# First inputs of a two-layer transformer loaded and used in four pieces, and the last stage's weights and first rows loaded during attention

## The chip, the cores and the metric

The kernel is one program for one core of a Trainium2 chip. A core has a matrix engine (TensorE, PE in the profile, with its weight loads as PEld), VectorE (DVE), ScalarE (ACT), GpSimd (POOL) and SyncE (SP). Here SP only waits, signals and issues transfers; ACT issues a few transfers as well. The metric is the device time of one execution in microseconds (us).

## The reference

Inputs are 4 sequences of 1,024 tokens of width 512 in float32, 4,096 rows in all. Two layers follow each other, each an attention part and a feed-forward part, each with a residual and a layer norm.

```python
x = layernorm(x + L0_attn(x))   # v = x Wv.T, q = x Wq.T, state[t] = lam * state[t-1] + v[t]
                                # y = layernorm(q * state) * ln_w + ln_b; (y * silu(x Wg.T)) Wo.T
x = layernorm(x + L0_ffn(x))    # fp8-rounded weights with scales, 1536 hidden: (silu(x G) * (x U)) Dn
x = layernorm(x + L1_attn(x))   # 16 heads of 32, softmax attention, q k v o with low-rank updates
x = layernorm(x + L1_ffn(x))    # ternary weights, 1408 hidden: (sigmoid(x W1.T) * (x W2.T)) W3.T
```

## The kernel before

The kernel runs four stages one after the other: `retention_phase` (first attention), `ffn_phase` with tag `ffn0_`, `attention_phase` (second attention) and `ffn_phase` with tag `ffn1_`, called by `ternary_ffn_stage`. Each stage is a block with one instruction stream for each engine, tied by semaphores. All engines meet between stages, after the stage's last stores have landed. Rows pass from stage to stage through the DRAM tensors `between`.

**Products in parts.** A float32 operand is split into a high part, a copy on ScalarE, and a low part, a subtraction on VectorE. Three products (high-high, high-low, low-high) or two are summed.

**First stage.** It takes 8 chunks of 512 tokens. For chunk 0, SP issues these transfers in this order: `Wv` whole into `w_raw` half 0 (L465), the transposed input of the chunk whole into `x_t` (L471), `Wq` into `w_raw` half 1 (L465), six transfers of short vectors (L479, L483), the rows `x_tok` (L524), then `Wg` and `Wo` (L465), each of which waits until the half of `w_raw` that it takes has been split. Then come the fp8 pieces, more short vectors and chunk 1's `x_t` and `x_tok`. ScalarE makes the high parts of `Wv`, `x_t` and `Wq` (L594, L600), the decay column (L665), and the high parts of `Wg` and `Wo`. VectorE makes the low parts in the order `Wv`, `x`, `Wq`, `Wg`, `Wo` (L681, L685) and only then scans chunk 0 (L738). TensorE runs `step` for chunk 0: the values (L874, 48 products), the queries (L883, 48), the transposes of the scanned state (L928, 16, behind all four scans), then the gate (L874 again, 48). ScalarE copies the queries (L613), makes the gates (L638) and then makes chunk 1's `x_hi` (L600); VectorE makes its `x_lo`, and TensorE goes on with chunk 1.

**Feed-forward stages.** Weights stay in SBUF, and 512-token chunks pass. `turn` transposes the chunk's rows on TensorE (L1330), ScalarE and VectorE split them (L1152, L1199), and `project` makes the gate and up tiles (L1349). In `ffn0_` the rows of the first two chunks are already in SBUF (`carried`), so SP only signals them (L1080). In `ffn1_` SP loads chunk 0's rows first (L1082), and then the weights in four pieces of two, three, three and three hidden tiles: ACT issues the first gate and up pieces (L1061, L1062), SP the rest (L1066 for `w3`). Chunk 1's rows come last in SP's queue. `project` and `down` wait for each piece at its first tile.

**Attention.** It runs 16 steps, four groups of heads for each of four sequences. `stack_step` (L1657) loads the stacked queries and keys of the next step on SP. In the last sequence SP reaches, after the loads for the last step, `load_skip` (L1644), which loads the rows for the residual; POOL adds the bias to them in the last step (L1753). The projections for the last step are made one step ahead, and the q, k and v weights in `kept`, the split input and the buffers `qk_hi` and `qk_lo` are not read after that.

Of the kernel before, what the change touches and what calls it, by code (L numbers as in the profile page):

```python
# [14 lines left out]
P = 128  # L15
D = 512
# [331 lines left out]
def retention_phase(nc, x_rows, x_turned, x_out, ident, weights, beta, ln_w, ln_b, kept, fp8_sources, fp8_targets,  # L348
# [14 lines left out]
    with ExitStack() as stack:  # L363
# [15 lines left out]
        x_t = sbuf("x_t", [P, KT, CHUNK])  # L379
# [4 lines left out]
        q_kept = sbuf("q_kept", [P, TT, D])  # L384
        y = sbuf("y", [P, TT, D])
# [23 lines left out]
        w_loaded = (sem("w_loaded0"), sem("w_loaded1"))  # L409
        w_hi_made, w_split = sem("w_hi_made"), sem("w_split")  # L410
# [50 lines left out]
        def _(sp):  # L461
            def load_weight(w):

                need(sp, w_split, w - 1)
                sp.dma_start(w_raw[:, w % 2], weights[w].rearrange("(t p) h -> p t h", p=P)  # L465
                             ).then_inc(w_loaded[w % 2], 16)

            def load_turned(c):

                need(sp, x_split, c)  # L470
                sp.dma_start(x_t[:], x_turned[:, bass.ds(c * CHUNK, CHUNK)].rearrange("(t p) n -> p t n", p=P)  # L471
                             ).then_inc(x_t_loaded, 16)

            load_weight(WV)
            load_turned(0)
# [43 lines left out]
            def step(i, c, u, front_only):  # L519
# [5 lines left out]
                if isinstance(c, int) and c == 0:  # L525
                    load_weight(WG)
                    load_weight(WO)
                    sp.wait_ge(w_split, 4)
# [62 lines left out]
        def _(act):  # L591
            def weight_high(w):
                act.wait_ge(w_loaded[w % 2], 16 * (w // 2 + 1))
                nc.scalar.copy(w_hi(w), w_raw[:, w % 2]).then_inc(w_hi_made, 1)  # L594

            def x_high(c):
                act.wait_ge(x_t_loaded, 16 * (c + 1))

                need(act, g_ready, c * KT)
                nc.scalar.copy(x_hi[:], x_t[:]).then_inc(x_hi_made, 1)  # L600
# [60 lines left out]
            weight_high(WV)  # L661
            x_high(0)
# [15 lines left out]
        def _(dve):  # L678
            def weight_low(w):
                dve.wait_ge(w_hi_made, w + 1)  # L680
                nc.vector.tensor_tensor(w_lo(w), w_raw[:, w % 2], w_hi(w), ALU.subtract).then_inc(w_split, 1)  # L681

            def x_low(c):
                dve.wait_ge(x_hi_made, c + 1)
                nc.vector.tensor_tensor(x_lo[:], x_t[:], x_hi[:], ALU.subtract).then_inc(x_split, 1)  # L685
# [152 lines left out]
            weight_low(WV)  # L838
            x_low(0)
# [25 lines left out]
        def _(pe):  # L865
# [12 lines left out]

            def to_tokens(which, parts, t, done):
# [24 lines left out]
            def first_use(w, c):  # L904

                if isinstance(c, int) and c == 0:
                    pe.wait_ge(w_split, w + 1)

            def step(i, c, u, front_only):
                pe.wait_ge(x_split, c + 1)  # L910
                first_use(WV, c)
                for k in range(KT):

                    need(pe, gate_made, (c - 1) * KT + k + 1)
                    to_channels(WV, k, v_ready)
# [45 lines left out]
def ffn_phase(nc, tag, x_in, x_out, ident, w_gate, w_up, w_down, hidden_tiles,  # L961
              gate_function, gate_scale, up_scale, down_scale, hidden_type, weight_sources, beside=None, carried=None, lora=None):
# [1370 lines left out]
```

## Time and profile before

| | us |
|---|---|
| median of 3 runs | 2865.61 (2863.93 to 2867.01) |
| profiled execution, its own time | 2865.91 |
| its span, first to last instruction | 2864.1 |
| PE busy in the span | 2648.5 (92%) |
| DVE busy | 1587.8 (55%) |
| ACT busy | 1129.0 (39%) |
| POOL busy | 959.3 (33%) |

A row of a timeline gives the start, the length, the engine, the code line, the operation, the tiles written and read, the count and, in brackets, how long the engine had been idle and what released it. The mean granted clock of TensorE over the span is 0.971 of full speed; 1.00 is 2.4 GHz and 0.50 is 1.2 GHz.

### The profile page before, as it was taken

The numbers are of one execution on the slowest core, as the hardware profiler recorded it, in microseconds if no ns is written. First come the engines' busy times: TensorE is split into PE (matmuls) and PEld (weight loads), VectorE is DVE, ScalarE is ACT, GpSimd is POOL, SyncE is SP. The second block draws the span as 40 slices with busy tenths as digits, with TensorE's granted clock in tenths as the row PEclk, the third lists the DMA queues.
The fourth block names the chain that finished last, engine by engine and source line by source line (L and its number), as shares of the span: only waits on it lengthen the run. The fifth ranks groups of instructions, "written<-read, shape, count | busy, mean of one in ns | idle before, by whom it ended". The sixth has DMA issues, their size and how long they took to land. (4 is left out here: it accounts for less than half of the span.)

```text
span 2864.1 us, 36501 instructions
## 1 busy us (share of the span) xinstructions
PE 2648.5 (92%) x13043; PEld 1252.0 (44%) x13043; DVE 1587.8 (55%) x2104; ACT 1129.0 (39%) x1832; POOL 959.3 (33%) x544
## 2 busy tenths in 40 slices
PE   7999979999999689999999999999998877999998
PEld 5888855555555422232333223332322223444443
DVE  4788855444467655565566556665565522444343
ACT  2323222222222215665546645566555632222221
POOL 0000000000000116777667766667666760000000
PEclk9999989999999879999999999999999998999999
DMA  4133352100013130212122210213012003001100
GB/s 158 59 136 112 118 203 88 33 30 30 30 63 124 61 88 13 73 46 84 34 64 75 74 46 23 82 46 96 23 60 63 27 1 119 30 30 42 46 30 30
DMA packets 106720, 185.56 MB, mean 65 GB/s; under 512 B 12736, under 2 KB 29248, under 8 KB 106176
## 3 DMA queue, kind: packets, MB, share of 16 engines
q1 hardware_dynamic: 101952, 178.17, 19.0%
q10 hardware_dynamic: 4608, 5.31, 0.6%
q8 instruction: 93, 1.52, 0.2%
q14 instruction: 67, 0.55, 0.1%
HBM read 113.86 MB, written 69.34 MB: 64 GB/s over the span
## 5 line engine op out<-in xcount | busy, mean ns | idle before, releaser
L1835 ACT ACTIVATE att_probs<-att_score_ps,att_exp_scale 128x512 f32<-128x512 f32 x1024 | 644.7, 684 | 482.8 <-PE att_score_ps L2096 468.7
L1933 DVE TENSOR_REDUCE att_row_max<-att_max_ps 128x1 f32<-128x1024 f32 x512 | 608.9, 1219 | 294.0 <-PE att_max_ps L2079 292.8
L1735 POOL TENSOR_TENSOR att_prob_sums<-att_prob_sums,att_probs 128x1024 f32<-128x1024 f32 x256 | 598.9, 2355 | 55.0 <-ACT att_probs L1835 53.6
L2096 PE MATMUL att_score_ps<-att_queries,att_keys 98*128 98x512 f16 x1024 | 328.9, 390 | 52.3 <-ACT att_probs L1835 41.6
L1137 POOL TENSOR_TENSOR ffn_var_eps<-ffn_moments,ffn_eps 128x4 f32<-128x4 f32 x16 | 5.2, 324 | 1021.7 <-DVE ffn_moments L1245 1021.7
L2079 PE MATMUL att_max_ps<-att_keys,att_queries 96*128 96x512 f16 x1024 | 312.8, 395 | 27.2 <-DVE att_row_max L1933 14.1
L2109 PE MATMUL att_mix_ps<-att_probs,att_v 128*32 128x512 f32 x2048 | 274.6, 620 | 2.1 <-DVE att_z L1965 2.0
L2096 PEld LDWEIGHTS att_score_ps<-att_queries,att_keys 98*128 98x128 f16 x1024 | 81.0, 98 | 383.7 <-ACT att_probs L1835 235.1
L1731 POOL TENSOR_TENSOR att_prob_sums<-att_probs 128x1024 f32<-128x1024 f32 x64 | 149.9, 2357 | 292.9 <-ACT att_probs L1835 292.9
L1170 ACT ACTIVATE ffn_gated<-ffn_gate_ps,gate_scale 128x512 f32<-128x512 f32 x96 | 66.1, 688 | 400.0 <-PE ffn_up_ps L1349 397.1
L1279 DVE TENSOR_TENSOR ffn_hidden<-ffn_up_ps,ffn_gated 128x512 f32<-128x512 f32 x88 | 60.7, 690 | 258.8 <-ACT ffn_gated L1170 258.8
L1282 DVE SCALAR_TENSOR_TENSOR ffn_hidden<-ffn_up_ps,up_scale,ffn_gated 128x512 f32<-128x512 f32 x96 | 71.9, 749 | 222.9 <-ACT ffn_gated L1170 222.3
L1170 ACT ACTIVATE ffn_gated<-ffn_gate_ps 128x512 f32<-128x512 f32 x88 | 52.5, 597 | 347.2 <-PE ffn_up_ps L1349 347.2
L2079 PEld LDWEIGHTS att_max_ps<-att_keys,att_queries 96*128 96x128 f16 x1024 | 94.5, 99 | 172.3 <-DVE att_row_max L1933 57.5
L1363 PE MATMUL ffn_down_ps<-w_down,ffn_hid_hi 128*128 128x512 f32 x384 | 166.3, 433 | 0.0
L2045 PE MATMUL att_fill_ps<-att_x_hi,kept 128*128 128x512 f16 x448 | 154.4, 379 | 10.3 <-DVE att_sums_turned L1944 10.3
L1363 PE MATMUL ffn_down_ps<-w_down,ffn_hid_lo 128*128 128x512 f32 x384 | 151.8, 395 | 0.0
L1349 PE MATMUL ffn_gate_ps<-ffn_x_hi,w_gate_up 128*128 128x512 f16 x384 | 147.3, 384 | 1.4 <-DVE ffn_x_lo L1199 1.4
L1349 PE MATMUL ffn_gate_ps<-ffn_x_lo,w_gate_up 128*128 128x512 f16 x384 | 146.5, 382 | 0.0
L1349 PE MATMUL ffn_up_ps<-ffn_x_hi,w_gate_up 128*128 128x512 f16 x384 | 145.8, 380 | 0.0
L1349 PE MATMUL ffn_up_ps<-ffn_x_lo,w_gate_up 128*128 128x512 f16 x384 | 145.8, 380 | 0.0
L1349 PE MATMUL ffn_gate_ps<-ffn_x_hi,w 128*128 128x512 f16 x352 | 133.4, 379 | 1.5 <-DVE ffn_x_lo L1199 1.5
(213 smaller groups left out, 4484.2 us busy)
## 6 DMA issues: line engine op xcount, KB each, us to landing
rows<-after_stage SPq DMA_DIRECT2D x24, 1024.0 KB, 8.6
att_queries<-att_query_rows SPq DMA_DIRECT2D x32, 384.0 KB, 4.9
att_keys<-att_key_rows SPq DMA_DIRECT2D x32, 384.0 KB, 6.1
ret_x_t<-in_L_attn_x_T SPq DMA_DIRECT2D x8, 1024.0 KB, 7.5
ret_x_tok<-in_L_attn_x SPq DMA_DIRECT2D x8, 1024.0 KB, 5.5
after_stage<-kept SPq DMA_DIRECT2D x8, 1024.0 KB, 4.4
after_stage<-ffn_total SPq DMA_DIRECT2D x8, 1024.0 KB, 5.2
att_query_rows<-att_qk_hi SPq DMA_DIRECT2D x32, 256.0 KB
```

Source lines behind the costliest of these rows:

```text
L1170: nc.scalar.activation(gated[:, (u * HT + j) % 2], gate_ps[:, tile_slot(last and u == 1, u, j)], gate_function, scale=scale).then_inc(gate ...
L1282: nc.vector.scalar_tensor_tensor(out=hidden[:, m], in0=up_ps[:, up_slot], scalar=up_scale[:, j:j + 1], in1=gated[:, m], op0=ALU.mult, op1= ...
L1349: last = nc.tensor.matmul(bank[:, tile_slot(final, u, j)], weight[:, k, j * P:(j + 1) * P], part[:, u, k], start=(k == 0 and part is x_hi) ...
L1363: last = nc.tensor.matmul(down_ps[:, t], part[:, j % RING, t * P:(t + 1) * P], w_down[:, j], start=(j == 0 and part is hid_hi), stop=(j == ...
L1731: nc.gpsimd.tensor_tensor(sums, probs[:, 0, heads], probs[:, 1, heads], ALU.add).then_inc(pooled, 1)
L1735: nc.gpsimd.tensor_tensor(sums, sums, probs[:, kt % RING, heads], ALU.add).then_inc(pooled, 1)
L1835: nc.scalar.activation(probs[:, kt % RING, PAIR * pair + i], score_ps[:, i], ACT.Exp, scale=exp_scale[:, 0:1]).then_inc(exp_made, 1)
L1933: nc.vector.tensor_reduce(row_max[:, t:t + 1], max_ps[:, t % 2], AX.XY, ALU.max, negate=True).then_inc(maxed, 1)
L2045: last = nc.tensor.matmul(bank, w_parts[a][:, which, k, group * P:(group + 1) * P], x_parts[c][:, k, half * CHUNK:(half + 1) * CHUNK], sta ...
L2079: last = nc.tensor.matmul(max_ps[:, t % 2, kh], queries[0:3 * HEAD, parity, j, qt * P:(qt + 1) * P], keys[0:3 * HEAD, parity, j, kh * CHUN ...
L2096: nc.tensor.matmul(score_ps[:, i], keys[:, g % 2, j, kt * P:(kt + 1) * P], queries[:, g % 2, j, half * CHUNK:(half + 1) * CHUNK], start=Tr ...
L2109: last = nc.tensor.matmul(mix_ps[j * HEAD:(j + 1) * HEAD, :], v[:, kt, (G_HEADS * g + j) * HEAD:(G_HEADS * g + j + 1) * HEAD], probs[:, kt ...
```

## The change

Three things change.

- **First stage.** `Wv` and chunk 0's `x_t` arrive in four pieces each, one for each 128 rows that the products contract over, issued in pairs by SP: eight transfers instead of two. ScalarE and VectorE split piece by piece, and a new `first_values` runs the 48 value products with the piece as the outer loop: 12 products for each piece, into four banks, behind that piece's splits. The other chunks are as before. The load of `Wg`, which waited for `Wv`'s split, now waits for all eight splits (`first_split`); `Wo` waits for `Wq`'s split as before, under a shifted count. The other counts shift by one as well.
- **Attention to last stage.** In the last sequence, after the loads for the last step and ahead of `load_skip`, SP issues four transfers: `w1`, `w2` and `w3` whole (1,408 KB each) and chunk 0's rows (1,024 KB). `ffn1_` then has no weight loads and no waits for pieces, and SP signals chunk 0's rows instead of loading them. Chunk 1's rows are loaded at the start of the stage.
- **Homes.** To make that possible, buffers that were allocated by stage become two lasting ones, `turned` (16 KB in each of 128 partitions) and `small` (8 KB), which stages reuse; `w1` and `w2` go over `kept`, `w3` over `turned`, the rows over `small`.

```diff
@@ retention_phase
-        x_t = sbuf("x_t", [P, KT, CHUNK])
+        x_t = turned[:, 0:2 * KT * CHUNK].bitcast(F32).rearrange("p (k n) -> p k n", k=KT)
...
             def load_weight(w):
-                need(sp, w_split, w - 1)
+                if w == WG:
+                    sp.wait_ge(first_split, 2 * KT)
+                need(sp, w_split, w - 2)
...
-            load_weight(WV)
-            load_turned(0)
+            for k in range(KT):
+                rows = slice(k * P, (k + 1) * P)
+                sp.dma_start(w_raw[:, 0, k], weights[WV][rows, :]).then_inc(first_loaded[k], 16)
+                sp.dma_start(x_t[:, k], x_turned[rows, 0:CHUNK]).then_inc(first_loaded[k], 16)
             load_weight(WQ)
...
-            weight_high(WV)
-            x_high(0)
+            for k in range(KT):
+                act.wait_ge(first_loaded[k], 32)
+                nc.scalar.copy(w_hi(WV)[:, k], w_raw[:, 0, k]).then_inc(first_hi_made, 1)
+                nc.scalar.copy(x_hi[:, k], x_t[:, k]).then_inc(first_hi_made, 1)
             weight_high(WQ)
...
-            weight_low(WV)
-            x_low(0)
+            for k in range(KT):
+                dve.wait_ge(first_hi_made, 2 * k + 1)
+                nc.vector.tensor_tensor(w_lo(WV)[:, k], w_raw[:, 0, k], w_hi(WV)[:, k], ALU.subtract
+                                        ).then_inc(first_split, 1)
+                dve.wait_ge(first_hi_made, 2 * k + 2)
+                nc.vector.tensor_tensor(x_lo[:, k], x_t[:, k], x_hi[:, k], ALU.subtract).then_inc(first_split, 1)
...
+            def first_values():
+
+                for k in range(KT):
+                    pe.wait_ge(first_split, 2 * k + 2)
+                    for k_out in range(KT):
+                        for n, (a, b) in enumerate(PRODUCTS):
+                            last = nc.tensor.matmul(chan_ps[:, k_out], w_parts[a](WV)[:, k, k_out * P:(k_out + 1) * P],
+                                                    (x_hi, x_lo)[b][:, k], start=(k == 0 and n == 0),
+                                                    stop=(k == KT - 1 and n == 2))
+                        if k == KT - 1:
+                            last.then_inc(v_ready, 1)
@@ ffn_phase
-                    if carried is not None and first:
+                    if first and u < carried:
                         sp.sem_inc(x_loaded[u], 16)
                     else:
-                        sp.dma_start(x_tok[:, u], tokens_of(x_in, c)).then_inc(x_loaded[u], 16)
-                    if first and u == 0:
-                        for n in range(len(weight_sources)):
-                            if n > 0:
-                                load_pair(sp, n)
-                            load_down(sp, n)
+                        sp.dma_start(x_tok[u], tokens_of(x_in, c)).then_inc(x_loaded[u], 16)
...
-            if weight_sources:
-                load_pair(act, 0)
             high_parts(0, 0)
@@ attention_phase
+                    if is_last(b) and g == GROUPS - 2:
+                        sp.wait_ge(qk_ready, 4 * STEPS)
+                        sp.wait_ge(v_ready, BATCH * TILES)
+                        sp.wait_ge(stored[0], 2 * 16)
+                        for target, source in next_loads:
+                            sp.dma_start(target, source).then_inc(next_loaded, 16)
                     if g == GROUPS - 1:
                         for u in range(HALVES):
                             load_skip(b, u)
...
+            sp.wait_ge(next_loaded, 16 * len(next_loads))
@@ build
+        w1, w2 = [kept[:, n * 2 * KT * D:(n + 1) * 2 * KT * D].bitcast(F16)[:, 0:wide] for n in range(2)]
+        w3 = turned[:, 0:wide]
+        first_rows = small.bitcast(F32).rearrange("p (t d) -> p t d", t=TT)
...
+                        [(w1, ternary[0]), (w2, ternary[1]), (w3, ternary[2]), (first_rows, tokens_of(between[2], 0))])
```

## Rows read from the trace of the kernel before

**Rows 1.** The page: busy time of each engine, share of the span and instructions.

```profile
PE 2648.5 (92%) x13043; PEld 1252.0 (44%) x13043; DVE 1587.8 (55%) x2104; ACT 1129.0 (39%) x1832; POOL 959.3 (33%) x544
```

**Rows 2.** Timeline of 0 to 30 us: what leads to TensorE's start.

```profile
2.45 0.49 SPq L471 DMA_DIRECT2D ret_x_t<-in_L_attn_x_T  x1
...
7.72 1.90 ACT L594 CAST w_down<-rows 128x2048 fp32r<-128x2048 f32 x1 [4.48 <-DMA rows<-in_L_attn_Wv]
...
10.35 1.90 ACT L600 CAST ret_x_hi<-ret_x_t 128x2048 fp32r<-128x2048 f32 x1 [0.72 <-DMA ret_x_t<-in_L_attn_x_T]
11.97 3.31 SPq L465 DMA_DIRECT2D rows<-in_L_attn_Wg  x1
...
14.63 0.80 PE L874 MATMUL ret_chan_ps<-ret_x_hi,w_down 128*128 128x512 f32 x1 [14.63 <-DVE ret_x_lo L685]
...
27.37 0.39 PE L883 MATMUL ret_tok_ps<-w_down,ret_x_hi 128*128 128x512 f32 x1
```

**Rows 3.** Timeline of 26 to 62 us: the chain of `Wo`, and TensorE after it.

```profile
26.36 1.91 ACT L594 CAST ret_o_hi<-rows 128x2048 fp32r<-128x2048 f32 x1 [0.66 <-DMA rows<-in_L_attn_Wo]
...
30.52 4.55 DVE L738 TENSOR_TENSOR_SCAN kept<-ret_decay,ret_chan_ps 128x512 f32<-128x512 f32 x4
...
38.26 1.91 PE L928 MATMUL ret_tok_ps<-ident,kept 128*128 128x128 f32 x16
39.92 0.48 PE L874 MATMUL ret_chan_ps<-ret_x_hi,w_down 128*128 128x512 f32 x1
...
55.87 0.78 PE L874 MATMUL ret_chan_ps<-ret_x_hi,w_down 128*128 128x512 f32 x1 [4.80 <-DVE ret_x_lo L685]
```

**Rows 4.** Stretches at the start: busy (count) by engine, PE clock, DMA share, GB/s.

```profile
10.00:12.00 2.00, 0.00 (x0) 0.00 (x0) 1.95 (x1) 1.65 (x1) 0.00 (x0) 1.00 1.04 398
12.00:14.00 2.00, 0.00 (x0) 0.00 (x0) 1.72 (x1) 1.16 (x2) 0.00 (x0) 1.00 0.20 40
```

**Rows 5.** DMA issues of 0 to 14 us: count, size, us from issue to landing.

```profile
ret_x_tok<-in_L_attn_x SPq DMA_DIRECT2D x1, 1024.0 KB, 13.0
```

**Rows 6.** Splits of 128x512 tiles, timeline of 80 to 90 us.

```profile
82.71 2.20 ACT L631 CAST ret_z_hi<-ret_z 128x512 fp32r<-128x512 f32 x4
...
85.88 2.49 DVE L777 TENSOR_TENSOR ret_z_lo<-ret_z,ret_z_hi 128x512 fp32r<-128x512 f32 x4
```

**Rows 7.** Timeline of attention's end and the last stage's start.

```profile
2371.72 0.38 SPq L1082 DMA_DIRECT2D ffn_x_tok<-after_stage  x1
...
2377.65 1.11 PE L1330 MATMUL ffn_gate_ps<-ident,ffn_x_tok 128*128 128x128 f32 x4 [18.95 <-DMA ffn_x_tok<-after_stage]
...
2382.47 0.39 PE L1349 MATMUL ffn_gate_ps<-ffn_x_hi,w 128*128 128x512 f16 x1 [1.54 <-DVE ffn_x_lo L1199]
```

**Rows 8.** The same place in stretches, columns as in rows 4.

```profile
2377.70:2381.00 3.30, 3.23 (x16) 3.00 (x16) 1.38 (x2) 1.66 (x4) 0.00 (x0) 0.59 1.12 334
...
2386.00:2390.00 4.00, 4.00 (x20) 1.80 (x19) 0.69 (x1) 1.01 (x2) 0.00 (x0) 1.00 1.07 360
```

**Rows 9.** DMA issues of the last stage's weights, columns as in rows 5.

```profile
w<-ternary_w SPq DMA_DIRECT2D x9, 384.0 KB, 8.6
```

**Rows 10.** Timeline of `ffn0_`'s start, whose rows are already in SBUF.

```profile
422.03 1.12 PE L1330 MATMUL ffn_gate_ps<-ident,rows 128*128 128x128 f32 x4 [12.62 <-SPq L1080]
...
427.11 0.61 PE L1349 MATMUL ffn_gate_ps<-ffn_x_hi,w_gate_up 128*128 128x512 f16 x1 [1.40 <-DVE ffn_x_lo L1199]
...
431.35 0.40 PE L1349 MATMUL ffn_up_ps<-ffn_x_hi,w_gate_up 128*128 128x512 f16 x1
```

**Rows 11.** A shorter idle stretch of TensorE, timeline of attention.

```profile
1707.69 0.79 PE L2096 MATMUL att_score_ps<-att_queries,att_keys 98*128 98x512 f16 x2 [2.44 <-issue]
```

**Rows 12.** Granted clock behind it, columns as in rows 4.

```profile
1708.00:1709.00 1.00, 1.00 (x6) 0.20 (x8) 0.00 (x0) 0.70 (x2) 0.00 (x0) 0.50 0.70 236
```

**Rows 13.** Timeline of the last two attention steps: PE and POOL.

```profile
2216.86 1.89 PE L2079 MATMUL att_max_ps<-att_keys,att_queries 96*128 96x512 f16 x4 [5.42 <-DMA att_keys<-att_key_rows]
...
2302.09 4.99 POOL L1753 TENSOR_TENSOR rows<-rows,att_bias_rows 128x512 f32<-128x512 f32 x4
```

More of the change, by code:

```diff
@@ L409, in retention_phase @@
         w_loaded = (sem("w_loaded0"), sem("w_loaded1"))
+        first_loaded = [sem("first_loaded%d" % k) for k in range(KT)]
+        first_hi_made, first_split = sem("first_hi_made"), sem("first_split")
         w_hi_made, w_split = sem("w_hi_made"), sem("w_split")
@@ L527, in step @@
                     load_weight(WO)
[L528 removed]
+                    sp.wait_ge(w_split, 3)
                     load_fp8(0)
@@ L906, in first_use @@
                 if isinstance(c, int) and c == 0:
-                    pe.wait_ge(w_split, w + 1)
+                    pe.wait_ge(w_split, w)
             def step(i, c, u, front_only):
[L910 to L915, printed above, removed]
+                if is_at(c, (0,)):
+                    first_values()
+                else:
+                    pe.wait_ge(x_split, c)
+                    for k in range(KT):
+                        need(pe, gate_made, (c - 1) * KT + k + 1)
+                        to_channels(WV, k, v_ready)
                 first_use(WQ, c)
@@ L981, in ffn_phase, with home @@
     with ExitStack() as stack:
[L982 to L987 removed]
+        def home(given, name, shape, dtype):
+            return given if given is not None else stack.enter_context(nc.sbuf_tensor(tag + name, shape, dtype))[:]
+        splits = home(split_home, "splits", [P, 4 * KT * CHUNK], F16).rearrange("p (a u k n) -> p a u k n", a=2, u=2, k=KT)
+        x_hi, x_lo = splits[:, 0], splits[:, 1]
+        products = home(hidden_home, "products", [P, 4 * CHUNK], F32).rearrange("p (a m n) -> p a m n", a=2, m=2)
+        gated, hidden = products[:, 0], products[:, 1]
         hid_hi = stack.enter_context(nc.sbuf_tensor(tag + "hid_hi", [P, RING, CHUNK], hidden_type))
@@ L1339, in project @@
                     pe.wait_ge(split, (c + 1) * KT)
[L1340 to L1343 removed]
+                for weight, bank, taken in ((w_gate, gate_ps, gate_made), (w_up, up_ps, hidden_made)):
                     if j >= 2:
@@ L1355, in down @@
                 pe.wait_ge(hid_lo_made, c * HT + j + 1)
-                if isinstance(c, int) and c == 0 and piece_at(j) is not None:
-                    pe.wait_ge(down_loaded[piece_at(j)], 16)
                 for t in range(TT):
@@ L1394, in _, with attention_phase @@
             over_pairs(pe, pair)
-def attention_phase(nc, x_in, x_out, ident, ones, w_hi, w_lo, bias_cols, biases, inverse, exp_scale, out_scale, x_tok):
+def attention_phase(nc, x_in, x_out, ident, ones, w_hi, w_lo, bias_cols, biases, inverse, exp_scale, out_scale, x_tok, turned,
+                    small, next_loads):
     tag = "att_"
@@ L1555, in attention_phase @@
         bias_rows = sbuf("bias_rows", [P, 2, D])
-        x_hi = sbuf("x_hi", [P, KT, SEQ], F16)
-        x_lo = sbuf("x_lo", [P, KT, SEQ], F16)
+        splits = turned.rearrange("p (a k n) -> p a k n", a=2, k=KT)
+        x_hi, x_lo = splits[:, 0], splits[:, 1]
         v = sbuf("v", [P, KEY_TILES, D])
```

100 lines of the change are left out of this document (39 added, 61 removed).

## Prediction

> **What bounds the kernel now.** I read the page first: TensorE is busy for 92% of the span [rows 1], so an edit is worth what it takes out of TensorE's idle stretches or adds to them. Then I listed who TensorE waits for. Both parts of the change sit at such a wait: the start, where it does nothing until 14.63 us [rows 2], and the step from attention to the last stage, where it stands still for 18.95 us [rows 7]. The chain of work that ended last covers only the final 10 us here, so each stage's chain has to be followed in the timeline.
>
> At the start the reader is to see two chains. One is `Wv` and `x_t`: they land at 7.7 and 10.35 us, are split, and let TensorE begin [rows 2]. The other is the transfer queue: `Wo` lands at about 26.3, its high part takes until 28.3, its low part until 30.6, and only then does VectorE begin the four scans, which end at 30.52 + 4.55 = 35.07 [rows 3]. TensorE needs those scans for the transposes at 38.26, and comes to them by its own work only 3.2 us after they are done.
>
> At the end of attention, the barrier falls at 2371.7: SP issues chunk 0's rows then, and TensorE's first transpose follows at 2377.65 [rows 7]. The weights that `ffn1_` loads at the same time hold nothing up: the first projection waits 1.54 us, for VectorE's split [rows 7].
>
> **First stage, what moves.** TensorE's start. One megabyte lands each 10.35 - 7.7 = 2.65 us when transfers follow each other [rows 2], so a pair of pieces (512 KB) takes 1.3 us; the first pair lands near 7.7 - 1.3 = 6.3 us, the last still at 10.35. SP's eight issues at 0.49 us each [rows 2] finish near 6, ahead of the transfers. A piece is two high parts of 2.20/4 = 0.55 us on ScalarE and a last low part of 2.49/4 = 0.62 on VectorE [rows 6]: 6.3 + 1.1 + 0.6 = 8.0 us for TensorE's first product instead of 14.63, and 12.1 for the last piece. Twelve products are the work of a quarter of 27.37 - 14.63 = 12.74 us [rows 2], so no later piece is waited for. The values end at 8.0 + 12.7 = 20.7, the queries 38.26 - 27.37 = 10.9 us later [rows 2, 3], at 31.6. `Wq` isn't late: it landed 2.65 us behind `x_t` and still comes third in the queue.
>
> **What stops it.** The scans. VectorE makes `Wg`'s and `Wo`'s low parts ahead of them, and neither arrives earlier. `Wg` now waits for the eighth split, at 12.2 us, as against an issue at 11.97 before [rows 2]; `Wo` waits for `Wq`'s split, as before. Both stand in a queue that is late anyway: the DMA engines moved 398 GB/s until 12 us and 40 GB/s for the next two, while the short vectors went through [rows 4], and `x_tok`, ahead of `Wg`, took 13.0 us to land, although a megabyte moves in 2.65 [rows 5]. So I leave the end of the scans at 35.07. The transposes start at 35.1, a gain of 38.26 - 35.1 = 3.1 us out of the 6.6 by which TensorE began earlier.
>
> The other 3.5 us become a new idle stretch from 31.6 to 35.1, and it has a price. After 2.44 us of idling TensorE ran at half the granted clock [rows 11, 12], and after 4.80 us too: the products at 55.87 [rows 3] are of that kind. Sixteen transposes took 39.92 - 38.26 = 1.66 us at full clock [rows 3] and 3.3 us at a granted clock of 0.59 [rows 8]; the difference is 1.6 us, and behind them the clock was up in the second case. I take this loss as certain enough to sum: 3.1 - 1.6 = 1.5 us gained.
>
> Bounds. Above: no loss of clock, 3.1. Below: SP's six extra issues (6 x 0.49 = 2.9 us) push the short vectors, `x_tok`, `Wg` and `Wo` back one for one: 3.1 - 2.9 - 1.6 = -1.4. I stay near the upper half because `Wg` was issued about 10 us before its bytes could move, so an issue 3 us later still meets a full queue. The waiting `Wg` holds back, on SP, `Wo`, the fp8 pieces and chunk 1's rows; the latter are used by ScalarE only behind the gates, past 51 us.
>
> From the transposes on, the stage is TensorE's work and waits on its own products (the 4.80 us before 55.87 come from ScalarE's `x_hi` behind the gates [rows 3]), so what is gained at 38.26 is passed on.
>
> Eight small splits in place of two pairs cost 4 x 2 x 0.62 = 5.0 us on VectorE against 4.6; they are hidden behind the transfers, and would cost 0.4 us if the transfers were instant. `first_values` has the same 48 products; its values come later within the run but 10 us ahead of the scans.
>
> **Attention to last stage.** Chunk 0's rows are there at the barrier, and SP only signals. The same signal in `ffn0_` released TensorE at once, at 422.03 [rows 10]. So the transposes start at 2371.7 instead of 2377.65: 5.9 us. What is late next is the barrier itself, which waits for attention's last store; that is unchanged. The weights removed from the stage's start gain nothing, since nothing waited for them.
>
> The clock bounds this. Here it was up by the first projection, 4.8 us after the first transpose [rows 7, 8]. In `ffn0_` it was up only at 431.35, 9.3 us after the first transpose, with 5.1 us to the first projection [rows 10], so ten products took 4.24 us; at 4.00/20 = 0.20 us or so each [rows 8] they take 2.1, and 0.3 us come from the later projection. The moved start may fall either way: 5.9, or 5.9 - 2.4 = 3.5. I take 5.9, the value of this very place; the median of before may hold either.
>
> The prefetch itself is 5.1 MB in the step before last, 14 us at 360 GB/s. I cost it at nothing: with the engines moving 360 GB/s TensorE did 20 products in 4.00 us, its full rate [rows 8]. The rows that `load_skip` brings behind it are needed at 2302 [rows 13], some 85 us later. SP's three added waits are for work that the loads just ahead of them already required.
>
> **A rule that speaks against.** The weights of `ffn1_` were already moved in pieces of 256 to 384 KB [rows 9], many in flight, and together they ran at 334 to 360 GB/s [rows 8], much as the whole megabytes did [rows 4]. The Trainium skill, page "DMA: Bandwidth & Descriptors", section "Bandwidth", advises transfers of at least 1 MiB for three quarters of the peak rate, and the first stage's pieces are a quarter of that. By that rule the pieces would land later than I put them; the trace does not bear it out for transfers in flight together.
>
> **The sum.** 5.9 + 1.5 = 7.4 us off the profiled execution's 2865.9 gives 2858.5. That execution lies 0.3 us above the median of 2865.61, so I forecast 2858.2.
>
> **Rivals.**
>
> *The start gives its full 3.1 us, with no loss of clock.* For it: the idle stretch of 3.5 us is my own small difference of two estimates. Against: a shorter one, of 2.44 us, was followed by half clock [rows 11, 12]. Total 9.0: 2856.6.
>
> *The last stage starts on a slow clock*, as `ffn0_` did [rows 10]. Total 5.0: 2860.6.
>
> *The start gives nothing or a little less.* The later issues delay `Wo`, as in the lower bound. For it: SP took 3.31 us over `Wg`'s issue alone [rows 2], so its queue can block. Total 4.5 to 5.9: 2859.7 to 2861.1.
>
> *Slower: pieces that pay the full latency one after another.* `Wv` landed 7.7 us into the run, about 5.7 after its issue, of which 2.65 are movement [rows 2]; a quarter that pays the other 3.0 each time takes 3.7 us, eight take 29.6, and the last lands at about 31.6. `Wg` waits for that split, 33.4, and lands 5.7 later, `Wo` 2.65 after it at 41.8, and 4.2 + 4.55 us later the scans end, at 50.5: the transposes come 12.2 us late, and 12.2 - 5.9 gives 6.3 us more, 2871.9. It decides once `Wo` lands 9 us late (35.3 instead of 26.3). Against it: the pieces of `ffn1_` [rows 8, 9].
>
> *Slower: the prefetch delays the last step's queries and keys*, for which TensorE already waits 5.42 us [rows 13]. If the engines shared their time among all that is issued, 1.5 MB would finish with 8.6 MB, 24 us instead of 5.4: 18 us lost, 2876. It decides when that wait passes 12.8 us. Against it: `load_skip`'s 2 MB stand just behind the same loads before, and the wait was no longer than the loads take.
>
> **How the numbers follow.** The forecast with its own spread 0.50 (2857 to 2859.5), no loss of clock 0.13, slow clock in the last stage 0.18, nothing from the start 0.14, the two slower ones 0.05 together. About 0.2% (5.7 us, a time of 2859.9) is what a measurement of this kernel can tell from no change. Faster: the first two cases, with a third of the third and a little of the fourth, 0.70. Slower 0.04. Same 0.26. The range of 8 in 10 leaves out the slower cases and the ends of the others: 2855.5 to 2862.
>
> **What would show it.** Timeline: TensorE's first product near 8.0 us; `ret_o_hi`'s copy still near 26.4 and the scans near 30.5; an idle stretch of some 3.5 us ahead of the state's transposes at 35.1, and half clock behind it. At the other end the first transpose of `ffn1_` at once behind the barrier, idle before it about 13 us instead of 18.95, and a steady wait of 5 us for the last step's keys. I am wrong if `Wg` or `Wo` lands at another time than before, if the clock at either place goes the other way, or if attention's steps grow under the prefetch.

## The result, and the profile after

The changed kernel takes 2854.74 us (median of six runs, 2850.15 to 2859.03); the kernel before, run beside it, 2865.1 us (2862.79 to 2869.6). The ratio is 0.9956, with a 95% interval of [0.9944, 0.9967]: faster, by 9.4 to 16 us. The forecast of 2858.2 us had the sign, and the measured time lies just below its range of 2855.5 to 2862. The profiled execution took 2856.47 us, its span 2854.7.

TensorE's busy time is what it was [rows 1]; the page of the changed kernel says:

```profile
span 2854.7 us, 36493 instructions
PE 2648.9 (93%) x13043; PEld 1254.1 (44%) x13043; DVE 1588.3 (56%) x2110; ACT 1129.5 (40%) x1838; POOL 959.3 (34%) x544
```

So the time came out of its idle stretches. The timeline of the changed kernel at the places of [rows 2, 3, 7] (start and duration in us, engine, line, operation and tiles; in brackets the idle time before it and what ended that):

```profile
7.79 0.79 PE L900 MATMUL ret_chan_ps<-ret_x_hi,w_down 128*128 128x512 f32 x1 [7.79 <-DVE ret_x_lo L854]
...
11.96 0.62 ACT L672 CAST w_down<-rows 128x512 fp32r<-128x512 f32 x1 [1.42 <-DMA turned<-in_L_attn_x_T]
13.94 2.14 SPq L469 DMA_DIRECT2D rows<-in_L_attn_Wg  x1
26.82 1.91 ACT L603 CAST ret_o_hi<-rows 128x2048 fp32r<-128x2048 f32 x1 [0.64 <-DMA rows<-in_L_attn_Wo]
30.97 4.55 DVE L749 TENSOR_TENSOR_SCAN kept<-ret_decay,ret_chan_ps 128x512 f32<-128x512 f32 x4
35.58 2.64 PE L957 MATMUL ret_tok_ps<-ident,kept 128*128 128x128 f32 x16 [3.38 <-DVE kept L749]
54.87 0.79 PE L889 MATMUL ret_chan_ps<-ret_x_hi,w_down 128*128 128x512 f32 x1 [4.80 <-DVE ret_x_lo L696]
...
2366.23 1.12 PE L1337 MATMUL ffn_gate_ps<-ident,small 128*128 128x128 f32 x4 [13.09 <-SPq L1094]
2371.31 3.59 PE L1353 MATMUL ffn_gate_ps<-ffn_splits,kept 128*128 128x512 f16 x8 [1.40 <-DVE ffn_splits L1206]
```

Three things are to be seen. TensorE begins 6.84 us earlier (14.63 before), but the second chunk begins only 1.0 us earlier (55.87 before): the transposes wait 3.38 us for the scans, which are a little later than before. The step to the last stage idles for 13.09 us in place of 18.95. And TensorE's clock was low in two places of this execution (start and end of a stretch; its length, then busy us and count of PE, PEld, DVE, ACT and POOL; the granted clock third from last, then the DMA engines' share and GB/s):

```profile
36.00:38.00 2.00, 2.00 (x16) 2.00 (x13) 1.73 (x3) 0.00 (x0) 0.00 (x0) 0.68 1.25 186
38.00:40.00 2.00, 2.00 (x7) 1.61 (x6) 1.90 (x4) 0.00 (x0) 0.00 (x0) 0.50 0.66 80
...
2366.23:2371.31 5.08, 3.68 (x17) 3.28 (x17) 2.77 (x4) 3.10 (x5) 0.06 (x2) 0.50 0.65 206
2371.31:2374.90 3.59, 3.59 (x9) 1.30 (x10) 0.00 (x0) 0.52 (x1) 0.00 (x0) 0.51 0.01 5
```

A single execution says little in whole microseconds, since those of one kernel lie up to 14 us apart. So the marks below are compared over all executions profiled for this study, and the times over several rounds.

### The profile page after: what moved, and what is told of

It reads as the page before. It is cut to its first block and busy times, and to the rows that moved or that the text cites. A ratio compares the mean times of both kernels' runs of the same rounds, so it can differ in the third digit from the quotient of the medians.

```text
span 2854.7 us, 36493 instructions
## 1 busy us (share of the span) xinstructions
PE 2648.9 (93%) x13043; PEld 1254.1 (44%) x13043; DVE 1588.3 (56%) x2110; ACT 1129.5 (40%) x1838; POOL 959.3 (34%) x544
## 5 line engine op out<-in xcount | busy, mean ns | idle before, releaser
L1179 ACT ACTIVATE small<-ffn_gate_ps,gate_scale 128x512 f32<-128x512 f32 x96 | 66.0, 688 | 397.9 <-PE ffn_up_ps L1353 394.9
L1286 DVE TENSOR_TENSOR ffn_products<-ffn_up_ps,ffn_products 128x512 f32<-128x512 f32 x88 | 60.7, 690 | 260.5 <-ACT ffn_products L1179 260.5
L1289 DVE SCALAR_TENSOR_TENSOR small<-ffn_up_ps,up_scale,small 128x512 f32<-128x512 f32 x96 | 71.9, 749 | 220.8 <-ACT small L1179 220.2
L1179 ACT ACTIVATE ffn_products<-ffn_gate_ps 128x512 f32<-128x512 f32 x88 | 52.5, 597 | 348.8 <-PE ffn_up_ps L1353 348.8
L2056 PE MATMUL att_fill_ps<-turned,kept 128*128 128x512 f16 x672 | 176.4, 379 | 10.3 <-DVE att_sums_turned L1955 10.3
L1353 PE MATMUL ffn_gate_ps<-turned,w_gate_up 128*128 128x512 f16 x768 | 182.2, 380 | 1.4 <-DVE turned L1206 1.4
L1353 PE MATMUL ffn_up_ps<-turned,w_gate_up 128*128 128x512 f16 x768 | 181.4, 379 | 0.0
L1353 PE MATMUL ffn_gate_ps<-ffn_splits,kept 128*128 128x512 f16 x704 | 168.0, 382 | 1.4 <-DVE ffn_splits L1206 1.4
L1353 PE MATMUL ffn_up_ps<-ffn_splits,kept 128*128 128x512 f16 x704 | 166.4, 379 | 0.0
L1365 PE MATMUL ffn_down_ps<-turned,ffn_hid_hi 128*128 128x512 f16 x352 | 133.4, 379 | 0.0
```

The costliest lines, as they stand in the source:

```text
L1179: nc.scalar.activation(gated[:, (u * HT + j) % 2], gate_ps[:, tile_slot(last and u == 1, u, j)], gate_function, scale=scale).then_inc(gate ...
L1289: nc.vector.scalar_tensor_tensor(out=hidden[:, m], in0=up_ps[:, up_slot], scalar=up_scale[:, j:j + 1], in1=gated[:, m], op0=ALU.mult, op1= ...
L1353: last = nc.tensor.matmul(bank[:, tile_slot(final, u, j)], weight[:, k, j * P:(j + 1) * P], part[:, u, k], start=(k == 0 and part is x_hi) ...
L1365: last = nc.tensor.matmul(down_ps[:, t], part[:, j % RING, t * P:(t + 1) * P], w_down[:, j], start=(j == 0 and part is hid_hi), stop=(j == ...
L2056: last = nc.tensor.matmul(bank, w_parts[a][:, which, k, group * P:(group + 1) * P], x_parts[c][:, k, half * CHUNK:(half + 1) * CHUNK], sta ...
```

## The experiments

**The two parts alone, and both kernels again.** The first two kernels have one half of the diff each; the third is the changed kernel and the fourth the kernel before.

> The kernel before with the pieces at the start alone (transfers, splits and first_values), without the prefetch and the lasting buffers. Theory A (two gains, the rest is the clock): the start is worth what its chain shows, 1.0 us at the second chunk's first product (54.9 instead of 55.9 us), give or take one restart of the clock: 2862 to 2865 against 2865, within 0.2%. Theory B (a gain outside the two places that I costed, in attention or through the new buffers): the same here, since neither is in this kernel. Theory C (the start is worth its full 3.1 us or more): 2860 to 2862.

Measured: 2861.03 us against 2867.74, ratio 0.998 [0.9969, 0.9991], so 5.7 us. The time is Theory C's, but the second chunk begins at 56.69 us, no earlier than before, so it isn't C's reason.

> The changed kernel with the start of the kernel before: the prefetch, the signalled rows and the lasting buffers stay, the first weights and inputs come whole. Theory A: 5.9 us off, the idle stretch before the last stage's first transpose 13.1 us instead of 18.95, and the attention steps as long as before to within 2 us: 2858 to 2860. Theory B: 9 to 10 us off, 2855 to 2856, with attention or the last stage shorter in the same place as in the changed kernel. Theory C: 6 to 7 us off.

Measured: 2860.68 us, ratio 0.9974 [0.9962, 0.9987], so 7.5 us. The idle time ahead of `ffn1_` is 13.10 us and attention's steps are as long as before, as Theory A has it; the time lies above its 5.9 us, with an interval that holds both.

> The changed kernel, unaltered, for a second trace and more times. Theory A: a time 7 us below the kernel before on average (2858, ratio 0.9975), while single executions scatter over 9 us; between the start and the end the stretches that were shorter in the first trace (ffn0_ by 2.6 us, the fifteenth attention step by 2.3) differ again, with other signs. Theory B: the ratio stays near 0.996 and the same stretches are short again.

Measured: 2855.31 us, ratio 0.996 [0.9946, 0.9974], as in Theory B.

> The kernel before, unaltered, for a second trace. Theory A: its stretches differ from those of its first trace by 1 to 3 us each, by where the clock falls and rises, while the start (14.6 us idle) and the step to the last stage (18.9 us idle) stay. Theory B: its stretches repeat to within 1 us, so that the changed kernel's shorter ones are the change's.

Measured: 2865.98 us in one run; the second chunk begins at 56.30 us, the last stage at 2375.41 after 19.36 us of idling. Theory A holds for `ffn0_`, whose 2.6 us were scatter of the kernel before (568.90 us from its first transpose to attention's in the first trace, 566.53 here, 566.28 in the changed kernel). It doesn't hold for the attention, whose steps are long again, as in Theory B (below).

The parts add up: 5.7 and 7.5 against 11.5 to 12.6 for both. The second part is what the forecast said (5.9, inside its interval of 3.7 to 10.9). The first is worth 2.6 to 8.9 us, and 1.5 was forecast. But its chain shows nothing of the kind: in the four traces with the old start and order so far (TensorE from 14.6 us; before, again, prefetch only, and "product order" below) the second chunk begins at 55.67 to 56.95, 56.20 in the mean; with the changed start (changed, again, start only, and "weights only" below) at 54.87 to 56.69, 55.70 in the mean. That is 0.5 us, and it isn't seen further on: the retention's last products (L981 in the changed kernel) begin at 396.52 and 396.64 in the mean of the same traces.

**The scans first.**

```
-            for w in (WQ, WG, WO):
-                weight_low(w)
+            weight_low(WQ)
             dve.wait_ge(decay_made, 1)
...
+            scan(0, 0)
+            weight_low(WG)
+            weight_low(WO)
```

> The changed kernel with VectorE's scan of the first chunk put ahead of the low parts of Wg and Wo. My theory (only the scans behind Wo stop the start): the scans begin near 24, when Wq's low part and the queries of the first tiles allow it, the transposes follow the last query product at about 32.5 instead of 35.6 without an idle stretch, and the half clock behind them is gone: 2.7 to 3 us from the earlier transposes and 1.6 us of clock, so the second chunk's first product is 4 us earlier than in the changed kernel (near 51) and the time is near 2850.5. Rival (the wait merely moves: the gate products need Wg's and Wo's low parts at once): the transposes are earlier, but an idle stretch as long opens at the gates, the second chunk begins at 54 to 55 as before, and the time stays at 2854.7.

Measured: 2850.02 us against 2866.78, ratio 0.9946 [0.9931, 0.996]. In its timeline the scans are over before `Wg` lands, the transposes stand right behind the queries, and the second chunk begins 4.9 us earlier than in the changed kernel:

```profile
19.68 4.55 DVE L749 TENSOR_TENSOR_SCAN kept<-ret_decay,ret_chan_ps 128x512 f32<-128x512 f32 x4 [1.30 <-PE ret_chan_ps L903]
...
31.03 1.91 PE L960 MATMUL ret_tok_ps<-ident,kept 128*128 128x128 f32 x16
...
49.96 0.79 PE L892 MATMUL ret_chan_ps<-ret_x_hi,w_down 128*128 128x512 f32 x1 [6.12 <-DVE ret_x_lo L696]
```

The retention's last products (391.04 against 396.28), attention's first transpose (983.76 against 989.04) and the last stage's (2360.83 against 2366.23) are 5.2 to 5.4 us earlier too. What is won at the transposes is passed on, and the scans behind `Wo` were what stopped it.

**The idle stretch filled.** In the first chunk, the last query tile's twelve products are done twice:

```
+                    if is_at(c, (0,)) and t == TT - 1:
+                        for k in range(KT):
+                            for n, (a, b) in enumerate(PRODUCTS):
+                                nc.tensor.matmul(tok_ps[:, t], ...)
                     to_tokens(WQ, (x_hi, x_lo), t, q_ready)
```

> The changed kernel with the first chunk's last query tile multiplied twice (12 products more, some 2.7 us, in the stretch in which TensorE has nothing to do). My theory (the half clock behind that stretch costs 1.6 us): the transposes begin at 35.6 as in the changed kernel, take 1.7 instead of 2.64 us, the granted clock shows no half speed between 36 and 40, and the second chunk's first product comes 1 to 2 us earlier than 54.9. Rival (the idle stretch doesn't set that clock): the half clock and the second chunk's start stay where they were. In the whole time the first gives -1.6 us, about the smallest that five rounds can show, so the marks decide.

Measured: 2856.15 us, ratio 0.9967 [0.9955, 0.9978]: by the time alone no difference from the changed kernel. The marks decide:

```profile
35.87 1.97 PE L963 MATMUL ret_tok_ps<-ident,kept 128*128 128x128 f32 x16 [2.18 <-DVE kept L749]
...
53.55 0.80 PE L889 MATMUL ret_chan_ps<-ret_x_hi,w_down 128*128 128x512 f32 x1 [4.80 <-DVE ret_x_lo L696]
```

and its stretches behind the idle time, the granted clock third from last:

```profile
36.00:38.00 2.00, 2.00 (x18) 1.96 (x19) 1.44 (x3) 0.00 (x0) 0.00 (x0) 1.00 1.21 224
38.00:40.00 2.00, 2.00 (x11) 1.61 (x10) 2.00 (x4) 0.00 (x0) 0.00 (x0) 1.00 0.80 79
```

The transposes begin 0.3 us later than in the changed kernel, but the granted clock stays at 1.00 and the second chunk begins 1.3 us earlier. The half clock behind the stretch thus cost 1.6 us, as forecast. The other traces agree: from the first transpose to the second chunk it is 17.68 us here, 17.61 or 17.62 in the four with the old start, and 19.06 to 20.05 in the four with the new one.

**The start held back.**

```
-                    pe.wait_ge(first_split, 2 * k + 2)
+                    pe.wait_ge(first_split, 2 * KT)
```

> The changed kernel, every instruction and load as in it, but TensorE's first product held until the last piece's split (near 13.9 us instead of 7.8). Theory 1 (the start is worth what arrives at the second chunk, and the remaining gain of the loads in pieces is scatter): no idle stretch ahead of the transposes, which start at 37.5, the second chunk near 55.3, attention's steps as long as in the kernel before, and a time of 2857 to 2859. Theory 2 (the shorter attention steps 7, 12 and 13, together 3 to 4 us in the traces of the kernels with a changed start, come with the changed instructions and not with the early first product): the steps stay at 73.7, 74.2 or less and 81.2 us, and the time stays within 1 us of the changed kernel, near 2855. Theory 3 (they come with the moment at which TensorE starts): the steps go back to 74.3, 74.6 and 82.8.

Measured: 2856.14 us, ratio 0.9966 [0.9955, 0.9978]. TensorE starts at 14.10 and the second chunk at 56.07, as before the change, and still most of the gain is there. The first theory gave the marks, but not the attention; the second theory was right. (What the expectation numbers 12 and 13 are the 11th and 12th steps. The 11th took 73.31 us, as the second theory has it; the 7th took 74.11, between the two; the 12th scatters in all kernels, and no weight lies on it.) So the surplus is not in the early first product. It lies in the attention: from the first to the last of the 16 places at which TensorE transposes `att_row_max`, the changed kernel takes 1189.14 us, this one 1186.26, and the kernel before 1192.76.

**Weights only.** The last stage loads its rows itself.

```
-  ... (w3, ternary[2]), (first_rows, tokens_of(between[2], 0))])
+  ... (w3, ternary[2])])
-  ... F16, [first_rows, second_rows], 1)
+  ... F16, [first_rows, second_rows], 0)
```

> The changed kernel with the last stage's weights loaded ahead but its first rows loaded at the stage's start, as before the change. My theory (the weights held nothing up, the rows alone do): the wait ahead of ffn1_'s first transpose is 18 to 20 us again, against 13.1, and its last piece is again the rows' transfer; the profiled span is 5 to 6 us longer than the changed kernel's, apart from the scatter of single executions. Rival (the weights' 5 MB at the barrier delay the rows, so moving the weights away is what makes the rows early): the rows land some 2 us sooner than the 5.7 us behind the barrier, and the wait is 15 to 17 us.

Measured: 2862.37 us in one run, span 2860.6. The last stage's first transpose waits for the rows as long as it did before the change:

```profile
2372.04 1.12 PE L1337 MATMUL ffn_gate_ps<-ident,small 128*128 128x128 f32 x4 [19.66 <-DMA small<-after_stage]
```

The weights had held nothing up; the rows are the whole gain of that part.

**Which engine's part shortens the attention.** Three kernels have, each alone in the kernel before, ScalarE's and VectorE's quarters behind whole loads, TensorE's order of products, and SP's eight pieces behind which everything waits for all. In their order, the lines added to the kernel before:

```
+                nc.scalar.copy(w_hi(WV)[:, k], w_raw[:, 0, k]).then_inc(first_hi_made, 1)
...
+                nc.vector.tensor_tensor(x_lo[:, k], x_t[:, k], x_hi[:, k], ALU.subtract).then_inc(first_split, 1)
```

```
+                if is_at(c, (0,)):
+                    first_values()
```

```
+                sp.dma_start(w_raw[:, 0, k], weights[WV][rows, :]).then_inc(w_loaded[0], 16)
+                sp.dma_start(x_t[:, k], x_turned[rows, 0:CHUNK]).then_inc(x_t_loaded, 16)
```

> The kernel before with only ScalarE's and VectorE's part of the change: Wv and the first rows are loaded whole, and their high and low parts made in quarters; TensorE waits for all of them and keeps its order. It starts near 14.7 us as before. If the shorter attention (about 1363.7 us in place of 1367.9, from its first transpose to the release of the last stage) hangs on this part, the attention takes 1362 to 1366 us and the time is 3 to 5 us below the kernel before; if it doesn't, 1367 to 1369 us and no difference in time.

> The kernel before with only TensorE's part of the change: the values' products go input tile by input tile, behind the same whole loads and splits. It starts near 14.6 us as before. If the shorter attention hangs on this part, it takes 1362 to 1366 us and the time is 3 to 5 us below the kernel before; if not, 1367 to 1369 us and no difference in time.

> The kernel before with only SP's part of the change: Wv and the first rows are loaded in eight pieces, and everything waits for all of them. My step for the queue: the last piece lands about when x_t did before, so TensorE starts within 1 us of 14.6; if the pieces cost bandwidth, it starts later than 15.6. If the shorter attention hangs on this part, it takes 1362 to 1366 us and the time is 3 to 5 us below the kernel before; if not, 1367 to 1369 us and no difference in time.

Measured: quarters 2863.72 us against 2868.01, ratio 0.9985 [0.9976, 0.9994]; order 2866.47, 0.9992 [0.9983, 1.0001]; pieces 2870.85, 1.0005 [0.9996, 1.0014]. By the expectations' measure, from attention's first transpose to its last product, the three take 1364.0, 1367.9 and 1367.3 us, and the fifteen steps alone 1189.22, 1193.33 and 1192.40: it is the quarters. (They also let TensorE begin at 13.50 us, so that the second chunk comes 0.7 us earlier than the mean above.) The third kernel also shows a price of the pieces when everything waits for all of them:

```profile
10.41 1.90 ACT L596 CAST w_down<-rows 128x2048 fp32r<-128x2048 f32 x1 [7.15 <-DMA rows<-in_L_attn_Wv]
...
16.89 0.80 PE L876 MATMUL ret_chan_ps<-ret_x_hi,w_down 128*128 128x512 f32 x1 [16.89 <-DVE ret_x_lo L687]
```

`Wv`, whose pieces alternate with those of `x_t`, is complete at 10.41 us where it was at 7.72; ScalarE splits it first, and TensorE begins 2.26 us later than with whole loads.

**Which of the two engines, and why.** Two kernels have ScalarE's or VectorE's quarters alone. Two more have six small copies in an idle time of the kernel before, on the one or the other engine, and one wait behind them:

```
+            for n in range(6):
+                nc.scalar.copy(x_hi[:, 0, n:n + 1], ident[:, n:n + 1]).then_inc(idle_made, 1)
```

```
+            for n in range(6):
+                nc.vector.tensor_copy(x_lo[:, 0, n:n + 1], ident[:, n:n + 1]).then_inc(idle_made, 1)
```

> The kernel before with only ScalarE's part: the high parts of Wv and the first rows in quarters, VectorE's low parts whole. If ScalarE's six more instructions shorten the attention: its 15 steps take 1186 to 1190 us, the two waits of 0.56 us for ScalarE's probabilities near 1665 and 1996 us are 0.28, and the time is some 4 us below the kernel before. If it hangs on VectorE: 1191.8 to 1193.3 us, the two waits at 0.56 and no difference in time.

> The kernel before with only VectorE's part: the low parts of Wv and the first rows in quarters, ScalarE's high parts whole. If VectorE's six more instructions shorten the attention: 1186 to 1190 us for its 15 steps and some 4 us less time; if it hangs on ScalarE: 1191.8 to 1193.3 us, the two waits near 1665 and 1996 us at 0.56, and no difference in time.

> The kernel before with six small copies more on ScalarE ahead of the first weights, in the time in which it waits for them anyway; nothing else is changed, and what they write is overwritten. If the place of the later instructions in ScalarE's program is what matters: attention's steps 1186 to 1190 us, the two waits at 0.28, some 4 us less. If the quarters themselves matter: everything as before, within 0.1%.

> The same with six small copies more on VectorE and none on ScalarE. If the place of the later instructions in VectorE's program is what matters: 1186 to 1190 us and some 4 us less. If it is ScalarE's, or the quarters themselves: everything as before, within 0.1%.

Measured, in this order: 2868.18 us (ratio 1.001 [1.0001, 1.0019]), 2866.34 (0.9999 [0.999, 1.0008]), 2866.1 (1.0001 [0.9992, 1.001]) and 2864.78 (0.9993 [0.9984, 1.0002]). By times, VectorE's kernel is 1.3 to 1.8 us below ScalarE's in either pair, with intervals that overlap; the second of the four also starts TensorE 1.4 us late (16.07). The traces separate them: the steps take 1192.37, 1189.78, 1192.61 and 1188.89 us. So six more instructions on VectorE do it, whatever they compute. In the time the expected 4 us are not to be seen for these two kernels: by the ratios it is 0.3 and 2.0 us. Taken together, the three kernels of the last two series with VectorE's six instructions have a mean ratio of 0.9992 and the four without 1.0002. That is some 2.8 us, of which 0.4 come from the start of the second chunk. The two waits of 0.56 us fall away as a reason: they are 0.28 in the kernels with ScalarE's copies, whose attention is long.

The difference sits in the 7th and the 11th of the 15 steps. In the traces without more instructions on VectorE (seven) the two together take 148.9 to 153.2 us, 150.4 in the mean; with them (eleven) 146.9 to 148.2, 147.4 in the mean. Here is the 7th step of "six on ScalarE", the longest of the seven (the others take 74.24 to 76.27 us), in the timeline SP's transfers and TensorE's wait:

```profile
1538.99 1.58 SPq L1675 DMA_DIRECT2D att_key_rows<-att_qk_hi  x2
1540.61 1.50 SPq L1675 DMA_DIRECT2D att_key_rows<-att_qk_lo  x1
1553.67 0.44 SPq L1661 DMA_DIRECT2D att_keys<-att_key_rows  x1
1559.01 0.60 PE L2083 MATMUL att_max_ps<-att_keys,att_queries 96*128 96x512 f16 x2 [1.78 <-DMA att_keys<-att_key_rows]
```

the transfers between 1539 and 1541 us by queue and kind (packets, MB, share of the engines):

```profile
q1 hardware_dynamic: 93, 0.19, 25.1%
q10 hardware_dynamic: 65, 0.01, 7.5%
q14 instruction: 1, 0.01, 1.0%
```

and the whole step, as in the stretches above:

```profile
1536.97:1613.37 76.40, 69.30 (x389) 23.30 (x385) 47.37 (x49) 49.61 (x83) 52.04 (x27) 0.98 0.17 52
```

The same three views of "six on VectorE" (the transfers between 1539.3 and 1541.3 us):

```profile
1539.30 1.22 SPq L1675 DMA_DIRECT2D att_key_rows<-att_qk_hi  x2
1540.55 1.23 SPq L1675 DMA_DIRECT2D att_key_rows<-att_qk_lo  x1
1553.27 0.44 SPq L1661 DMA_DIRECT2D att_keys<-att_key_rows  x1
1558.00 0.60 PE L2083 MATMUL att_max_ps<-att_keys,att_queries 96*128 96x512 f16 x2 [0.66 <-DMA att_keys<-att_key_rows]
```

```profile
q1 hardware_dynamic: 102, 0.20, 26.1%
q10 hardware_dynamic: 60, 0.01, 7.7%
```

```profile
1537.27:1610.68 73.41, 67.62 (x389) 22.86 (x385) 47.18 (x49) 49.54 (x83) 51.90 (x27) 1.00 0.17 54
```

Counted from the step's first transpose (1536.97 and 1537.27), SP issues `att_key_rows` at 2.02 us in both. In the first kernel a packet of instructions (queue 14, kind "instruction") is loaded within the next microsecond, while SP is still issuing; SP's three issues end 0.63 us later, the rows of keys are complete 0.70 us later (SP issues `att_keys` at 16.70 against 16.00), TensorE waits 1.12 us longer for the keys, and the rest is clock (0.98 against 1.00). In the second kernel the packet is loaded some 8 us earlier, ahead of the transfer. It is so in both steps of all eighteen traces: in the seven without more instructions on VectorE the packet lies 2.6 to 3.0 us into the step and `att_keys` is issued at 16.63 to 16.72, without exception; in the eleven with them no packet lies there and the issue is at 15.76 to 16.08. The clock comes in where the wait is long. In five of the fourteen steps without them TensorE waited 1.73 to 2.51 us for the keys, and half clock followed behind that wait; these five take 76.12 to 76.90 us. In the other nine, and in all 22 steps with them, the wait was at most 1.25 us, no half clock followed it, and the step took 73.3 to 74.7 us.

**A faster version.** On top of the scans first, SP loads the second chunk's rows right behind `Wo`, ScalarE and VectorE split them in quarters, and TensorE multiplies them tile by tile:

```
-                    x_high(c + 1)
+                    make_gate(c, range(KT - 1))
+                    second_high(0)
+                    make_gate(c, (KT - 1,))
+                    for k in range(1, KT):
+                        second_high(k)
```

> The kernel with the scans first, in which the second chunk's rows are also loaded ahead of the fp8 pieces and split and multiplied tile by tile, like the first chunk's. It fills the idle stretch ahead of the second chunk (6.12 us with the scans first). My theory: a high part of a quarter is 0.55 us and its low part 0.62, so TensorE waits about 1.5 us in place of 6.12, and the half clock behind the stretch goes or gets shorter: 4.6 us and up to 2 us of clock, a time near 2844. Rival (what is won at the start is lost again before the retention ends): retention's end stays near 391 and the time near 2850.

Measured: 2845.42 us against 2868.01, ratio 0.9922 [0.9908, 0.9935]; it beats both kernels. The second chunk's first product in the timeline, and the stretch behind it:

```profile
45.85 0.50 PE L927 MATMUL ret_chan_ps<-ret_x_hi,w_down 128*128 128x512 f32 x1 [1.50 <-DVE ret_x_lo L712]
```

```profile
45.85:50.00 4.15, 4.15 (x18) 3.46 (x19) 1.90 (x3) 1.27 (x3) 0.00 (x0) 1.00 0.18 28
```

The 6.12 us are 1.50, the granted clock behind them is full, and the retention's last products begin at 384.46 in place of 391.04, 6.6 us earlier. By the times it is 4.6 us (medians) to 5.8 us (each against the kernel before beside it).

## Why the prediction was right or wrong

*TensorE's start at 8.0 us*: right (7.43 to 7.79 in the seven traces that have it); no later piece held it up, and the queries end at 32.2 (31.6 forecast).

*`Wg` and `Wo` land as before*: wrong by about 1 us. `ret_o_hi`'s copy comes at 26.28 to 26.54 in the four traces with the old start (to 26.86 in the two with six copies) and at 26.82 to 27.90 in five with the new one (changed, again, start only, weights only, start held). That is the direction of the lower bound, at about a third of its size. Whether SP's six extra issues do it or `Wg`'s later issue (13.94 us against 11.97), wasn't told apart. Nor did the last piece land at 10.35: its copy starts at 11.96. The Trainium skill, page "DMA: Bandwidth & Descriptors", section "Bandwidth", advises transfers of 1 MiB or more. At the start the trace agrees with it in direction: between 6 and 12 us the engines moved 334 GB/s in the changed kernel and 375 before. The prediction had set that rule aside on the strength of `ffn1_`'s pieces [rows 8, 9]. The late last piece cost TensorE nothing directly, since it had a piece to work on by then.

*An idle stretch of 3.5 us, and 1.6 us of clock behind it*: right for the first profile (3.38 us; 4.73 to 5.47 in three others, whose scans come later still), and for the clock (1.6 by the filled stretch). Together with the point before, 0.5 us is left at the second chunk, where 1.5 was forecast inside bounds of -1.4 and 3.1.

*What is gained at the transposes is passed on*: right, and shown by the scans first, whose 4.9 us at the second chunk are 5.4 at the last stage.

*The last stage, 5.9 us*: right. Its first transpose idles 13.09 to 13.12 us where the rows are loaded ahead and 18.69 to 20.27 where they are not. In the changed kernel's first profile the clock was slow as in the rival, at a price of 2 us (from first transpose to end 488.4 us); in its second and in "prefetch only" it was not (486.6). The kernel before goes either way there too (486.5 and 488.8).

*The prefetch costs nothing*: right. The last step's keys are waited for 4.04 to 5.57 us in the eight traces with the rows or weights loaded ahead, and 3.23 to 5.64 in the ten without (5.42 in [rows 13]).

*Eight small splits in place of two pairs, hidden behind the transfers*: this is the step that failed. As work they are hidden. But they are six instructions more on VectorE, and all that follows in its program is loaded at another time: two instruction loads no longer meet the keys' transfer in the attention. Over all fifteen steps the eleven traces with them are 3.8 us shorter in the mean, 3.0 of it in those two steps. The other 0.8 us are spread over steps that scatter by 1 to 3 us, and are not traced to a cause. The forecast had no term for it, so the start, which the times put at 4 to 6 us, was summed at 1.5. With 0.5 + 3.8 + 5.9 = 10.2 us the sum would have been 2855.4. That the time lies less than 1 us outside the range is in part luck: the start was put 1.0 us too high, which took up a quarter of the 3.8 us left out.

What stays open: how one packet of instructions delays 0.75 MB of rows by 0.7 us. The traces show them together in 14 steps and neither in the other 22, and the place of the packet follows VectorE's program; whether it is the packet itself or VectorE's wait for what it carries wasn't told apart. The times alone would not have proved it, as the six copies on VectorE gave 0.9993 with an interval that reaches past 1. And the new start's own share, 0.5 us, is a difference of means of four traces each, with a scatter as large, and may be nothing.

## What to carry to other kernels

When an early start is bought, look for what comes next in the same chain and move that too: here the scans stood behind two splits they don't need, and on top of the eight pieces their order moved all that follows by 5 us, where the pieces had moved the second chunk by 0.5. The order without the pieces was not run. Compare a gain with the marks along the whole program, not with its own place alone: a surplus that shows up a millisecond later in code that nobody touched is real time, but it belongs to where instructions happen to be loaded, and the next edit may take it away. A part that is undone with its instructions left in place (the start held back) tells the two apart.

## What the hardware did that I had not expected

In the 14 steps in which one fell beside the keys' transfer, SP's three issues took 3.1 to 3.4 us instead of 2.4 to 2.7, and the data came 0.7 us later in the pair shown. In five of them TensorE's clock fell behind the wait too, so that the step is 1.5 us longer in the mean.

Two megabytes in eight pieces were complete about 1.6 us later than in two (11.96 against 10.35), although SP had issued all eight by 5.7 us. And the clock behind a restart isn't a constant: after the barrier the granted clock was still 0.51 in the 3.59 us of the first projections in one profile of the changed kernel, and 1.00 in the other, which moves a single execution by 2 us.
